# A third step with its own tables in a four-image attention block: expert products, projections and a convolution placed over other groups

### Which function is being tuned?

```python
x = x + conv3x3(group_norm(x))                    # 128 channels, 32 x 32 pixels, 32 images
t = tokens(x)                                     # 1024 tokens of 128 channels for each image
# attention block, 16 heads of 8 channels
q = ring(cos(layer_norm(t) + rx_theta))           # the same tensor is query, key and value
a = softmax(q @ q.T / sqrt(8)) @ q
x1 = layer_norm(layer_norm(t) + a @ w_comb.T + b_comb) * g1 + beta1
h = relu((cos(x1[..., :8]) * cos(ry_theta)) @ w1.T + b1)       # 8 -> 512
t = t + layer_norm(x1 + h @ w2.T + b2) * g2 + beta2            # 512 -> 128
# mixture of 8 experts, the best 2 of each token
u = layer_norm(t)
p = softmax(u @ router_w + router_b); best two, rescaled to sum 1
t = t + sum over the chosen experts of p_e * (u @ expert_w[e] + expert_b[e])
x = images(t)
```

### What does the change do?

The third step gets tables of its own (`THIRD_JOBS`, `THIRD_PARTS`, `THIRD_FINISH_PARTS`). Of the first image, the experts of blocks 6 and 7 (four products of two halves) are no longer done in the second step but in groups 0, 1, 4 and 5 of the third, under the stage "tail"; GpSimd adds their shares there, ahead of and between its first operations on the next image. In the second step the second half of the convolution takes eleven groups (29 to 39) in place of seven, and the jobs behind it come later. In the third step the projections take six groups for each half in place of four, and the second half's hidden products come later.

```diff
@@ -105,22 +105,46 @@
     return sorted((job for part in parts for job in part), key=lambda job: job[0])
 
 
+LATE_EXPERTS = (6, 7)
+
+
+def experts_of(stage, blocks, *groups):
+
+    assert len(groups) == 2 * len(blocks)
+    return [(group, stage, "expert", blocks[n // 2], n % 2) for n, group in enumerate(groups)]
+
+
 JOBS = in_order(
+    in_pieces("finish", "combine", 1, (2, 3), (3, 1)),
+    in_pieces("conv", "conv", 0, (4, 3), (5, 3), (6, 4), (7, 4), (8, 7), (10, 4), (11, 2)),
+    at_groups("finish", "features", (12, 0, 0)),
+    at_groups("finish", "hidden", (13, 0, 0), (14, 0, 1), (15, 0, 2), (16, 0, 3)),
+    in_pieces("finish", "project", 0, (17, 4), (18, 4), (19, 5), (20, 3)),
     at_groups("finish", "hidden", (21, 1, 0), (22, 1, 1), (23, 1, 2), (24, 1, 3)),
-    in_pieces("finish", "project", 0, (17, 4), (18, 4), (19, 5), (20, 3)),
+    in_pieces("finish", "project", 1, (25, 6), (26, 4), (27, 1), (28, 5)),
+    in_pieces("conv", "conv", 1, (29, 3), (30, 2), (31, 2), (32, 3), (33, 2), (34, 3), (35, 2), (36, 3), (37, 2), (38, 3), (39, 2)),
+    at_groups("finish", "turn_tokens", (40, 0, 0), (41, 1, 0)),
+    at_groups("finish", "route", (42, 0, 0)),
+    at_groups("conv", "tokens", (43, 0, 0), (45, 1, 0)),
+    at_groups("finish", "turn_gates", (49, 0, 0)),
+    at_groups("finish", "expert_bias", (50, 0, 0), (53, 1, 0)),
+    in_pieces("attend", "combine", 0, (55, 2), (56, 2)),
+    experts_of("finish", range(LATE_EXPERTS[0]), 47, 48, 51, 52, 54, 57, 58, 59, 60, 61, 62, 63))
+
+THIRD_JOBS = in_order(
+    experts_of("tail", LATE_EXPERTS, 0, 1, 4, 5),
+    in_pieces("finish", "combine", 1, (2, 3), (3, 1)),
+    at_groups("finish", "features", (12, 0, 0)),
     at_groups("finish", "hidden", (13, 0, 0), (14, 0, 1), (15, 0, 2), (16, 0, 3)),
-    in_pieces("finish", "combine", 1, (2, 3), (3, 1)),
-    in_pieces("conv", "conv", 1, (29, 4), (30, 3), (31, 3), (32, 6), (33, 5), (34, 2), (35, 4)),
-    in_pieces("attend", "combine", 0, (51, 2), (52, 2)),
-    at_groups("finish", "turn_gates", (45, 0, 0)),
-    at_groups("finish", "expert_bias", (46, 0, 0), (49, 1, 0)),
-    at_groups("finish", "features", (12, 0, 0)),
-    experts_at(43, 44, 47, 48, 50, 53, 54, 55, 56, 57, 58, 59, 60, 61, 62, 63),
-    at_groups("finish", "turn_tokens", (36, 0, 0), (37, 1, 0)),
-    in_pieces("finish", "project", 1, (25, 6), (26, 4), (27, 1), (28, 5)),
-    in_pieces("conv", "conv", 0, (4, 3), (5, 3), (6, 4), (7, 4), (8, 7), (10, 4), (11, 2)),
-    at_groups("conv", "tokens", (39, 0, 0), (41, 1, 0)),
-    at_groups("finish", "route", (38, 0, 0)))
+    in_pieces("finish", "project", 0, (17, 3), (18, 2), (19, 3), (20, 2), (21, 3), (22, 3)),
+    at_groups("finish", "hidden", (23, 1, 0), (24, 1, 1), (25, 1, 2), (26, 1, 3)),
+    in_pieces("finish", "project", 1, (27, 3), (28, 3), (29, 3), (30, 3), (31, 2), (32, 2)),
+    at_groups("finish", "turn_tokens", (36, 0, 0), (38, 1, 0)),
+    at_groups("finish", "route", (39, 0, 0)),
+    at_groups("finish", "turn_gates", (46, 0, 0)),
+    at_groups("finish", "expert_bias", (47, 0, 0), (50, 1, 0)),
+    in_pieces("attend", "combine", 0, (51, 4)),
+    experts_of("finish", range(BLOCKS), 44, 45, 48, 49, 52, 53, 54, 55, 56, 57, 58, 59, 60, 61, 62, 63))
 
 FIRST_JOBS = in_order(
     at_groups("second", "peaks", (43, 0, 0), (47, 1, 0)),
@@ -137,9 +161,6 @@
 FIRST_TOGETHER = (4, 12, 14, 16, 18, 32, 34, 36, 40, 48, 50, 52, 54, 58, 61)
 LAST_TOGETHER = (1,)
 
-
-
-LATE_EXPERTS = (6, 7)
 
 
 LAST_JOBS = in_order(
@@ -184,9 +205,9 @@
 STEADY_PARTS = {
     "place_values_1": (10,),
     "context_0": (43, 48, 49),
-    "moments_1": (54, 58),
+    "moments_1": (58, 60),
     "context_1": (55,),
-    "normalise_1": (60, 62),
+    "normalise_1": (62, 63),
     "normalise_keys_1": (4,),
     "cosine": (13, 14, 16, 17, 18, 18, 18, 18, 23, 25),
     "products": ((25, 1, 3), (27, 3, 5), (28, 5, 6), (33, 6, 7), (33, 7, 8)),
@@ -195,9 +216,11 @@
     "channel_moments": (48, 53),
     "group_moments": (56, 58),
     "normalise_image": (0, 2, 3),
-    "moments_0": (45, 48, 51, 52),
-    "normalise_conv_0": (56, 57),
+    "moments_0": (49, 51, 53, 54),
+    "normalise_conv_0": (58, 59),
 }
+
+THIRD_PARTS = {**STEADY_PARTS, "moments_1": (54, 58), "normalise_1": (60, 62)}
 
 FIRST_PARTS = {
     "place_values_1": (),
@@ -246,13 +269,17 @@
     "normalise_2": (26, 33),
     "moments_3": (26, 27, 34),
     "normalise_3": (34, 35),
-    "split_half": (38, 53),
-    "rank": (39, 40, 41),
-    "weigh": (42,),
-    "gates": (43,),
-    "exponentials": (42,),
-    "turn_image": (58, 6),
+    "split_half": (42, 57),
+    "rank": (43, 44, 45),
+    "weigh": (46,),
+    "gates": (47,),
+    "exponentials": (46,),
+    "turn_image": (63, None),
 }
+
+THIRD_FINISH_PARTS = {**FINISH_PARTS, "moments_2": (23, 23, 33), "centre_2": (27, 34), "normalise_2": (28, 34),
+                      "moments_3": (28, 29, 35), "normalise_3": (35, 36), "split_half": (39, 53), "rank": (40, 41, 42),
+                      "weigh": (43,), "exponentials": (43,), "gates": (44,), "turn_image": (60, 12)}
 
 LAST_FINISH_PARTS = {
     "context": (1,),
@@ -305,7 +332,7 @@
 
 def numbered(stages):
 
-    jobs = LAST_JOBS if "half0" in stages else FIRST_JOBS if "second" in stages else JOBS
+    jobs = LAST_JOBS if "half0" in stages else FIRST_JOBS if "second" in stages else JOBS if "conv" in stages else THIRD_JOBS
     jobs = [job for job in jobs if job[1] in stages]
     out, number = [], 0
     for job in jobs:
@@ -324,6 +351,10 @@
     stages = tuple(stage for stage, ahead in OFFSET.items() if 0 <= step + ahead < IMAGES)
     extra = {0: ("second",), LAST: ("half0",)}
     return stages + extra.get(step, ())
+
+
+def finish_parts_of(stages):
+    return LAST_FINISH_PARTS if "half0" in stages else FINISH_PARTS if "conv" in stages else THIRD_FINISH_PARTS
 
 
 def is_last(at):
@@ -624,13 +655,13 @@
 
             return slice(half * HALF, (half + 1) * HALF)
 
-        def job_counter(step, stages, of_half0=False):
+        def job_counter(step, stages, apart=None):
 
 
             jobs, _ = numbered(stages)
             base = before(step, lambda of: numbered(of)[1])
             where = {(kind, i, 0 if kind in PIECES else j): number for _, stage, kind, i, j, number in jobs
-                     if of_half0 == (stage == "half0") and is_whole(kind, i, j)}
+                     if (stage == apart if apart else stage not in ("half0", "tail")) and is_whole(kind, i, j)}
             return jobs, base, where
 
         def wait_taken(engine, base, where, *which):
@@ -1309,7 +1340,7 @@
             def step_program(step, phase, stages):
                 jobs, base, _ = job_counter(step, stages)
                 for group in range(GROUPS):
-                    if "finish" in stages and group in (LAST_FINISH_PARTS if "half0" in stages else FINISH_PARTS)["exponentials"]:
+                    if "finish" in stages and group in finish_parts_of(stages)["exponentials"]:
                         exponentials(step + OFFSET["finish"], 0)
                     if "half0" in stages and group in HALF_PARTS["exponentials"]:
                         exponentials(LAST, 0)
@@ -1479,10 +1510,11 @@
                 nc.gpsimd.tensor_tensor(of(at).x1_bias[:, blocks_of(half), :], part, everywhere(offset1_bias),
                                         ALU.add).then_inc(x1_bias_ready, 1)
 
-            def mix(at, stages, base, where, blk):
+            def mix(at, base, where, blk, biased=True):
 
                 tiles = of(at)
-                wait_taken(pool, base, where, "expert_bias", blk // 4, 0)
+                if biased:
+                    wait_taken(pool, base, where, "expert_bias", blk // 4, 0)
                 wait_taken(pool, base, where, "expert", blk, 1)
                 pair = tiles.gated[:, blk % 2, :, :]
                 link(nc.gpsimd.tensor_tensor(pair[:, 0, :], pair[:, 0, :], pair[:, 1, :], ALU.add))
@@ -1523,12 +1555,18 @@
                     bias_residuals(0, 0, 0)
                     bias_residuals(0, 0, 1)
                 keyed_phase = (phase + OFFSET["keys"]) % UNROLL
+                late = "tail" in stages and "half0" not in stages
+                if late:
+                    late_where = job_counter(step, stages, "tail")[2]
+                    mix(step + OFFSET["tail"], base, late_where, LATE_EXPERTS[0], False)
                 if "finish" in stages:
                     scale_x1(finish, 0)
                     bias_x1(finish, 0)
                     layer_rstd(1, finish, 1)
                     scale_x1(finish, 1)
                     bias_x1(finish, 1)
+                if late:
+                    mix(step + OFFSET["tail"], base, late_where, LATE_EXPERTS[1], False)
                 if "keys" in stages:
                     if "finish" in stages:
                         pool.wait_ge(feature_ready, finish + 1)
@@ -1548,32 +1586,32 @@
...
                 if "finish" in stages:
-                    mix(finish, stages, base, where, 5)
```

(28 more changed lines are left out.)

### What does the profiler show before the change?

One profiled execution on the slowest core, in us unless ns is written; L12 is line 12 of the kernel. 1 busy time (PEld: TensorE's weight loads), 2 busy tenths in 40 slices (PEclk: granted clock), 3 DMA queues, 4 the chain that ended last, 5 costly groups with the idle time before them and its releaser, 6 DMA issues.

```text
span 574.0 us, 15073 instructions; the slowest of 8 cores (573.2 to 574.0 us)
## 1 busy us (share of the span) xinstructions
PE 536.6 (93%) x6343; PEld 185.9 (32%) x6343; DVE 402.3 (70%) x1112; ACT 506.4 (88%) x604; POOL 167.4 (29%) x222
## 2 busy tenths in 40 slices
PE   7998998999889999999998999999979989999998
PEld 3432222232222333323222432232214323422575
DVE  4786948969785886767756886556754578485776
ACT  2259999999999998999999999999998999799652
POOL 5110102134136001126865002047810202444240
PEclk9999999999999999999999999999999999999999
DMA  4410010004320000032322000241330000000021
GB/s 135 104 37 2 2 38 1 1 12 131 123 74 1 1 3 1 15 82 81 83 75 39 2 2 3 53 98 38 113 68 2 2 1 2 2 1 2 7 40 41
DMA packets 28676, 21.82 MB, mean 38 GB/s; under 512 B 18928, under 2 KB 21176, under 8 KB 28608
## 3 DMA queue, kind: packets, MB, share of 16 engines
q1 hardware_dynamic: 27600, 20.34, 13.2%
q10 hardware_dynamic: 1008, 0.51, 0.4%
HBM read 11.34 MB, written 8.39 MB: 34 GB/s over the span
## 4 chain that ended last, share of the span: by engine, by line
PE 49%; ACT 38%; DVE 8%; POOL 2%; issue 1%; DMA 1%; SPq 0%; DVEq 0%; POOLq 0%
ACT probs L1320 37%; PE sums_acc L909 19%; PE bank L922 9%; PE scores L888 7%; PE bank L801 5%; PE scores L922 4%; PE scores L801 1%; PE sums_acc L922 1%; DMA ident<-in_identity 1%; DVE block_stats L1713 1%; POOL rstd L1459 1%; PE scores L782 1%; POOL rstd L1584 0%; DVE sums L1983 0%; DVE hidden L2080 0%
## 5 line engine op out<-in xcount | busy, mean ns | idle before, releaser
L1320 ACT ACTIVATE probs<-scores 128x1024 f32<-128x1024 f32 x512 | 477.7, 1069 | 20.1 <-PE scores L888 18.8
L909 PE MATMUL sums_acc<-probs,values 128*32 128x512 f32 x2048 | 266.5, 603 | 1.8 <-DVE sums L1983 1.6
L888 PE MATMUL scores<-keys_queries 32*128 32x512 f16 x1024 | 101.0, 384 | 22.8 <-ACT probs L1320 19.8
L888 PEld LDWEIGHTS scores<-keys_queries 32*128 32x128 f16 x1024 | 25.9, 91 | 148.9 <-ACT probs L1320 127.0
L1457 POOL TENSOR_TENSOR variance<-token_stats,eps 128x4 f32<-128x4 f32 (+1 forms) x33 | 7.8, 236 | 203.7 <-DVE token_stats L1716 196.7
L909 PEld LDWEIGHTS sums_acc<-probs,values 128*32 128x32 f32 x2048 | 43.5, 108 | 71.6 <-issue 59.5
L1488 POOL TENSOR_TENSOR hidden<-hidden 128x512 f32<-128x512 f32 x22 | 28.2, 1283 | 72.0 <-DVE x L2076 58.3
L2080 DVE TENSOR_TENSOR hidden<-bank,gates_unscaled 128x512 f32<-128x512 f32 x44 | 30.3, 688 | 26.2 <-PE bank L922 25.7
L801 PE MATMUL bank<-padded,w_conv 128*128 128x512 f16 x162 | 40.5, 385 | 0.0
L922 PE MATMUL bank<-w_expert,normed 128*32 128x512 f16 x540 | 37.4, 379 | 0.5 <-DVE hidden L2080 0.5
L1459 POOL TENSOR_TENSOR rstd<-variance,minus_half 128x4 f32<-128x4 f32 (+1 forms) x33 | 31.8, 965 | 2.6
(11 more groups left out here) (369 smaller groups left out, 638.0 us busy)
## 6 DMA issues: line engine op xcount, KB each, us to landing
key_rows<-turned SPq DMA_DIRECT2D x12, 256.0 KB
query_rows<-turned SPq DMA_DIRECT2D x12, 256.0 KB
keys_queries<-key_rows SPq DMA_DIRECT2D x12, 256.0 KB
keys_queries<-query_rows SPq DMA_DIRECT2D x12, 256.0 KB
image<-in_x SPq DMA_DIRECT2D x3, 512.0 KB, 3.6
out_image<-image_out SPq DMA_DIRECT2D x32, 32.0 KB, 1.9
sums<-in_conv_w SPq DMA_DIRECT2D x1, 576.0 KB, 6.5
image<-in_x SPq DMA_DIRECT2D x2, 256.0 KB, 3.7
```

The lines of the kernel that those rows point to most:

```text
L888: last = nc.tensor.matmul(scores[pair % 3][:, head % 2 * HALF:(head % 2 + 1) * HALF], keys[rows, quad, 128 * blk:128 * (blk + 1)], queries ...
L909: last = nc.tensor.matmul(sums_acc[STRIP * head:STRIP * (head + 1), :], values[:, blk, 8 * (quad // 2) + 2 * head + quad % 2, :], probs[:, ...
L1320: nc.scalar.activation(probs[:, at % RING, :], scores[at % 3][:, :], ACT.Exp, scale=SCORE_SCALE).then_inc(probs_ready, 1)
```

### What were the times without the change?

| | before |
|---|---|
| time, median of three runs | 576.2 us |
| the profiled execution | 575.83 us |
| its span on the slowest core | 574.0 us |
| TensorE matmuls busy | 536.6 us (93%) |
| ScalarE busy | 506.4 us (88%) |
| VectorE busy | 402.3 us (70%) |
| GpSimd busy | 167.4 us (29%) |
| chain that ended last: TensorE / ScalarE / VectorE | 49% / 38% / 8% |

### What was expected?

ScalarE's exponentials were taken to fill nearly the whole span, stopping only where TensorE brings scores late. The sum was 576.2 - 1.4 (convolution) - 0.7 (projections) + 0.4 (moved experts) = 574.5 us, range 572.3 to 576.7 us.

### Faster or slower?

The edit cost 3.8% of the run time.

The changed kernel took 598.7 us (median of four runs) against 576.3 us of the kernel before beside it: 1.038 times, 95% interval 1.0368 to 1.0397. The other three of the changed kernel have the median 598.1 us, so a difference taken from 598.7 us can be 0.6 us too large. In the profiled execution (599.32 us) the cores' spans run from 587.4 to 597.5 us, where those of the kernel before lie between 573.2 and 574.0 us. The time is that of the slowest core; the mean span of all cores over the executions rose by 18.4 us, from 573.6 to 592.0 us.

What follows compares the result with a forecast made beforehand.

Steps and rivals of the forecast that it cites:

- The second step's convolution, over more groups, gains 1.4 us: Second step, around 211 to 231 us: fewer convolution products in groups 29 to 33 win 1.4 of 2.6 us idle.
- The jobs behind the convolution come later at no cost: Second step, behind the convolution: not stated in the prediction, whose sum holds no charge for these later jobs.
- Spread projections in the third step gain 0.7 us: Third step, 321 to 341 us: projections of two or three pieces a group give back half of 1.4 us idle, 0.7 us.
- The experts at the third step's start cost 0.4 us: Third step, groups 0, 1, 4 and 5: four expert products, 3.3 us of TensorE, charged 0.4 us.
- The strongest way to the other side, 578 us: Third step's start: experts' 3.3 us and the bank wait stall scores, convolution gains nothing, 578 us; chance of slower 0.12.

### Why was the prediction wrong?

The prediction was 574.5 us, 0.3% faster; the kernel took 598.7 us, 3.8% slower. **The main cause:** TensorE works its instructions in order, and all side products, the filler products among them (one matmul that no result depends on, in each group of the third step without a job), share one PSUM bank. The new tables let VectorE take some products out of that bank only behind long serial chains of VectorE and GpSimd. TensorE then stops at the next product that needs the bank, ahead of the next scores, and ScalarE, which sets the pace, runs dry.

On core 1 the exponentials lost 6.6 us in 290 to 310 us and 6.9 us in 360 to 380 us, where the kernel before lost nothing. The longest stop of TensorE in each, 3.9 and 3.4 us, is at a filler product; with the fillers left out, the kernel took 584.7 us, 14.0 of the 22.6 us less. The new table of the third step makes the second of these holes: the last projection ends in group 32 and the token transposes stand in group 36, but VectorE with GpSimd needs 12.8 us (over six groups of 1.94 us) between them. With only these transposes moved two groups later, the kernel took 587.2 us, 11.5 us less. Both runs also lack a further hole at 400 us, 6.3 us deep on the slowest core (core 6) and 1.8 us on core 1, whose cause is open; measured by the mean span of all cores they gave back 10.3 and 7.3 of 18.4 us. The gains overlap and do not add up.

Point by point:

- *The second step's convolution, over more groups, gains 1.4 us.* Right: the idle time of the exponentials in 211 to 231 us fell from 2.62 to 1.27 us.
- *The jobs behind the convolution come later at no cost.* Not stated, but the sum took it so, and it is wrong. At the second step's end VectorE waits to normalise for GpSimd's root (280.3 to 281.3 us on core 1), which stands behind GpSimd's mix of an expert block four groups later than before; 2.1 us were lost in 280 to 290 us. With the second step put back alone, the kernel took 595.1 us, 3.6 us less, the gain at 220 us given back; the cores' mean span fell by 1.4 us.
- *Spread projections in the third step gain 0.7 us.* This step failed most. It read the 1.4 us of idle time in 321 to 341 us as lying at the first half's hidden and projection products; in the kernel before the first half's hidden products stand at 311 to 317 us, in a gapless stretch, and 321 to 341 us hold the end of the first half's projection and the second half's hidden and projection products. And it priced TensorE's pieces and left out what hangs on the last of them. In 320 to 360 us the exponentials lost 2.1 us in the changed kernel and 1.7 us before, both on core 1, so even there nothing came; and the next hole, 360 to 380 us, lost 6.85 us where nothing was lost before. With the third step's finish work put back on its old groups, and the moved experts left where they are, the kernel took 585.0 us, 13.7 us less (the hole at 400 us closed with it).
- *The experts at the third step's start cost 0.4 us, as scores are made two groups ahead and VectorE and GpSimd have slack there.* This failed too. In the changed kernel 6.6 us were lost in 290 to 310 us. VectorE has idle time there, but spends it waiting in its own order: between the taking of group 4's product and that of group 5's stand moments, GpSimd's root, normalising and GpSimd's scaling, 298.3 to 303.6 us, of which VectorE itself works 2.5 us. With group 5's product taken ahead of them, the kernel took 593.9 us; with the filler products left out, whose first waits for that taking, the exponentials lost nothing in 300 to 310 us, though VectorE took the product as late as before. Scores made two groups ahead hide 3.9 us at most (an estimate, 2 x 1.94 us), less than the 5.3 us of the chain. And with all the rest put back, the moved blocks still cost 3.9 us (580.0 us): the 2.1 us lost in 310 to 320 us stand behind 23 us of VectorE's work in its own order, broken only by one expert product of TensorE and by GpSimd's root and scaling.
- *The strongest way to the other side, 578 us.* It named the wait for the one bank, at the third step's start alone, and charged it with TensorE's 3.3 us instead of VectorE's chain. The mechanism was in the text; its place in the middle of the step, the fillers that wait for the bank, and its size were not.

The fall of the clock comes on top. TensorE on core 1, changed kernel (start:end, length, PE, PEld, DVE, ACT, POOL busy, clock, DMA share, GB/s):

```profile
302.00:304.00 2.00, 0.00 (x0) 0.00 (x0) 0.60 (x2) 0.00 (x0) 1.85 (x2) 1.00 0.00 0
...
306.00:308.00 2.00, 2.00 (x13) 0.21 (x5) 1.87 (x4) 1.20 (x2) 1.64 (x3) 0.50 0.00 0
308.00:310.00 2.00, 2.00 (x21) 0.43 (x18) 1.73 (x8) 1.78 (x2) 0.00 (x0) 0.94 0.00 0
```

After a stretch with no TensorE work the granted clock falls to 0.5, the 1.2 GHz level, and rises again once TensorE has been busy: a group's four scores take 0.55 us for 0.33, its sums 1.87 us for 0.99. The Trainium skill, page "TensorE: Matmul & The Clock Gate", section "Part 1: The HAM clock gate", says that the throttled state is the default and that activity releases it; by that rule a long stop is followed by slow products, and the trace agrees behind both deep holes. This makes the first group after a hole 1.1 us longer in TensorE, so TensorE catches up late; behind the hole in the middle the second group is slow too (its sums take 1.66 us).

What stays open is the fourth hole. Core 6, changed kernel, TensorE in order of time:

```profile
401.74 1.06 PE L940 MATMUL sums_acc<-probs,values 128*32 128x512 f32 x6
406.74 1.01 PE L940 MATMUL sums_acc<-probs,values 128*32 128x512 f32 x1 [3.94 <-issue]
```

TensorE stands for 3.9 us in the middle of a group's sums, behind six of their eight matmuls, and waits for nothing that the profile shows. On this core the exponentials lose 6.25 us in 400 to 410 us, on core 1 1.8 us, on core 3 0.15 us as in the kernel before; so it is a good part of why core 6 is the slowest. It appears in the three kernels that keep the transposes of the third step in groups 36 and 38 together with the fillers (the changed one, the one with group 5's product taken first, the one with the second step put back), on most of their cores, and on no core of the four others. The queue of key transposes moves data at that time. On all of these cores TensorE stops at the same instruction, and 1.0 to 1.4 us after it goes on a transfer of 16 KB of an instruction queue begins (q8 on the page; one for about each 250 of TensorE's instructions). On cores 0 and 3 of the changed kernel, which do not stop, the transfer at that place took 4.7 and 4.2 us, where most take 0.9 to 1.5 us. So the loading of TensorE's instructions beside the key transposes is the nearest suspect. Against it stands that, on the cores that stop, the transfer before had ended over 5 us ahead of the stop. No run tested it, and why TensorE stands there was not shown.

### What carries over to other kernels?

Before work is moved to where an engine has idle time, follow the one shared buffer: who must free it, what that engine does in program order just ahead of it, and how long that chain takes against the groups left for it. A duration of the producer is not the price; here 0.7 us hoped for from smoother projections turned into most of the loss (13.7 us came back when they were undone). A filler product should not wait for a buffer that real products share: leaving the fillers out of the changed kernel took 14.0 us off. A filler with a place of its own was not tried.

### What was not expected of the hardware?

Without any filler product in the third step the granted clock stayed at 1.00 in all stretches where attention ran on, and fell only behind the hole in the middle (0.66 in 360 to 370 us on core 1). And an unexplained stop of TensorE, up to 3.9 us long, came and went with the order of side products 30 us ahead of it.
